# GpSimd's preparations for a second attention and a mixture of experts, placed between scalings of the first attention

### What does this kernel compute?

```python
x = x + L0_xattn(layernorm(x), ctx, ctx)      # 16 heads of 64, 128 context rows + 128 memory rows
x = x + L0_ffn(layernorm(x))                  # h = LN(x)*gamma + beta; h + 0.5*(silu(h@w1 + b1)@w2 + b2)
x = x + L1_xattn(layernorm(x), ctx)           # 16 heads of 8, softmax(q k^T / sqrt(8)) v, then @ Wo + bo
x = x + L1_ffn(x)                             # 8 experts, top 2, capacity 320, plus a shared expert
# L1_ffn: silu(x@sg) * (x@su) @ sd  +  the chosen experts' silu(xg@rg) * (xg@ru) @ rd, weighted, scattered back
```

### What was edited?

Seven things are done at once.

1. The selection tile, the zeros and the split of the shared expert's weights are made in pieces, one behind each of the scalings 8 to 15 of the first attention, instead of in one go in the feed-forward. The shared weights are loaded by SyncE during the first attention.
2. The split of the first two routed experts moves from the feed-forward to the start of the second attention, behind the first query transfers on GpSimd. Their raw weights use the buffer of the shared expert's raw weights.
3. k_blocks, q_blocks and v_wide are filled by transfers from a tile of zeros and one of ones during the feed-forward, not by GpSimd memsets at the start of the second attention. The keys of the first chunk are placed there too.
4. The query transfers of the second attention are issued by GpSimd, not by SyncE.
5. The output bias of the second attention is added to x by GpSimd ahead of the residual, not by VectorE behind it.
6. The transfer of sd (the shared expert's down weights) has a semaphore of its own, on which TensorE waits in the mixture.
7. Some buffers are allocated at other places and times.

```diff
@@ -232,6 +232,10 @@
 
 
 
+        m.ident = ident
+        prepare_second_attention(nc, m, lasting)
+        prepare_experts(nc, m, T, lasting)
+
         wq = sb("wq", [P, 2, HD], F32R)
         wk = sb("wk", [P, 2, HD], F32R)
         wv = sb("wv", [P, 2, HD], F32R)
@@ -338,6 +342,7 @@
             sp.dma_start(fs[0], T["L0_ffn_fc1_scales"].partition_broadcast(P)).then_inc(ffn_loaded, 16)
             sp.dma_start(fs[1], row(T["L0_ffn_fc2_scales"].rearrange("g d -> (g d)")).partition_broadcast(P)).then_inc(ffn_loaded, 16)
             next_context(rounds[0])
+            m.load_shared(sp)
             with sp.Fori(1, PAIRS - 2) as pair:
                 next_context(Round(pair))
 
@@ -390,14 +395,20 @@
                     chain.add(pool.tensor_tensor(w2f[:, :, :].rearrange("p t d -> p (t d)"), w_ffn[:, 1, :], fs[1], ALU.mult)).wait()
                 elif step == 5:
                     chain.add(pool.tensor_copy(w1f[:, 0, :], w_ffn[:, 0, :])).wait()
-                else:
+                elif step == 6:
                     pool.tensor_tensor(w1f[:, 1, :], w_ffn[:, 0, :], w1f[:, 0, :].bitcast(F32), ALU.subtract).then_inc(ffn_set, 1)
-
-            for quad in range(8):
+                    pool.memset(m.zeros[:], 0.0).then_inc(m.zeros_set, 1)
+                    pool.memset(m.ones[:], 1.0).then_inc(m.zeros_set, 1)
+                elif step < 12:
+                    m.build_select(pool, step - 7)
+                elif step < 15:
+                    m.split_shared(pool, step - 12)
+
+            for quad in range(16):
                 scale_probs(quad, quad % 2)
                 if quad:
                     weights_of_ffn(quad - 1)
-            with pool.Fori(4, 4 * PAIRS) as two:
+            with pool.Fori(8, 4 * PAIRS) as two:
                 for unit in range(2):
                     scale_probs(two * 2 + unit, unit)
 
@@ -922,10 +933,12 @@
         m.beta, m.bq1, m.mq, m.w1f, m.w2f = R_BE, R_QE, R_MQ, w1f, w2f
         m.b2_bc, m.wqe, m.k1T, m.v1, m.wo1 = b2_bc, wqe, k1T, v1, wo1
         m.bo1_bc = bo1_bc
-        prepare_second_attention(nc, m, lasting)
-        prepare_experts(nc, m, T, lasting)
+        m.late_buffers()
+        blocks_of_second = ExitStack()
+        prepare_blocks(nc, m, blocks_of_second)
         feed_forward(nc, m)
         second_attention(nc, m)
+        blocks_of_second.close()
         mixture(nc, m, T, out)
 
 
@@ -951,7 +964,10 @@
         n2_ready, h_full, h_copied, hT_ready = sem("f_n2_ready"), sem("f_h_full"), sem("f_h_copied"), sem("f_hT_ready")
         y_full, y_ready, z_full, z_read, chained = sem("f_y_full"), sem("f_y_ready"), sem("f_z_full"), sem("f_z_read"), sem("f_chained")
         with nc.Block() as block:
-            m.load_experts(block)
+            @block.sync
+            def _(sp):
+                m.load_experts(sp)
+                m.blank_blocks(sp)
 
             @block.tensor
             def _(pe):
@@ -1122,16 +1138,53 @@
     m.select = keep("select", [P, H, P], BF16)
     m.select_set = lasting.enter_context(nc.semaphore("select_set"))
 
-    def build(pool):
-
-        chain = Chain(pool, m.select_set)
-        chain.add(pool.memset(m.select[:], 0.0)).wait()
-        for part in range(3):
-            chain.add(pool.affine_select(out=m.select[:], in_=m.select[:], compare_op=ALU.not_equal, fill=1.0, base=-part * H,
-                                         pattern=[[-1, H], [0, P]], channel_multiplier=1)).wait()
-        chain.add(pool.tensor_copy(m.ident_b[:], m.ident[:])).wait()
+    def build(pool, step):
+
+        part = step - 1
+        if step == 0:
+            ins = pool.memset(m.select[:], 0.0)
+        elif part < 3:
+            ins = pool.affine_select(out=m.select[:], in_=m.select[:], compare_op=ALU.not_equal, fill=1.0, base=-part * H,
+                                     pattern=[[-1, H], [0, P]], channel_multiplier=1)
+        else:
+            ins = pool.tensor_copy(m.ident_b[:], m.ident[:])
+        ins.then_inc(m.select_set, 1)
+        pool.wait_ge(m.select_set, step + 1)
 
     m.build_select = build
+
+
+def prepare_blocks(nc, m, stack):
+
+    keep = lambda name, shape, dt=F32: stack.enter_context(nc.sbuf_tensor(name, shape, dt))
+    G, H = 4, 16
+    m.kc = keep("s_kc", [P, 2, G, 256], F32R)
+    m.k_blocks = keep("s_k_blocks", [P, 2, G, 4, P], F32R)
+    m.q_blocks = keep("s_q_blocks", [P, 2, G, 4, P], F32R)
+    m.v_wide = keep("s_v_wide", [P, 2, 2, H, 32])
+    m.blank = stack.enter_context(nc.semaphore("s_blank"))
+    m.keys_in = [[stack.enter_context(nc.semaphore(f"s_keys_in{parity}{b}")) for b in range(2)] for parity in range(2)]
+
+    def fill(sp, dst, src):
+        sp.dma_start(dst, src.rearrange("p (t d) -> p t d", t=1).to_broadcast([P, dst.shape[1], P])).then_inc(m.blank, 16)
+
+    def place_keys(sp, parity, b, batch):
+        S, DH = P, 8
+        keys = bass.ds(batch * S, S)
+        sp.dma_start(m.kc[:, parity, :, b * S:(b + 1) * S].bitcast(F32), m.k1T[:, :, keys].bitcast(F32)).then_inc(m.keys_in[parity][b], 16)
+        for j in range(4):
+            rows = slice(32 * j, 32 * j + 3 * DH)
+            sp.dma_start(m.k_blocks[rows, b, :, j, :].bitcast(F32), m.k1T[rows, :, keys].bitcast(F32)).then_inc(m.keys_in[parity][b], 16)
+
+    def blank_blocks(sp):
+        fill(sp, m.k_blocks[:].bitcast(F32).rearrange("p b g j s -> p (b g j) s"), m.zeros[:])
+        sp.wait_ge(m.blank, 16)
+        place_keys(sp, 0, 0, 0)
+        place_keys(sp, 0, 1, 1)
+        fill(sp, m.q_blocks[:].bitcast(F32).rearrange("p b g j s -> p (b g j) s"), m.zeros[:])
+        fill(sp, m.v_wide[:].rearrange("p a b h (x d) -> p (a b h x d)", d=32).rearrange("p (t d) -> p t d", d=P), m.ones[:])
+
+    m.blank_blocks, m.place_keys = blank_blocks, place_keys
 
 
 def second_attention(nc, m):
@@ -1154,16 +1207,13 @@
         xt = sb("s_xt", [P, 2, 2 * S], F32R)
         q1h = sb("s_q1h", [P, 2, 2, 256], F32R)
         q1T = sb("s_q1T", [P, 2, G, 256], F32R)
-        kc = sb("s_kc", [P, 2, G, 256], F32R)
+        kc, k_blocks, q_blocks, v_wide, blank, keys_in = m.kc, m.k_blocks, m.q_blocks, m.v_wide, m.blank, m.keys_in
         nmx = sb("s_nmx", [P, 2, 4, G])
         rest = sb("s_rest", [P, 2, H])
         parts = sb("s_parts", [P, 3, H], BF16)
         shift = sb("s_shift", [P, 2, S], BF16)
         pT = sb("s_pT", [P, 4, G * S])
 
-        k_blocks = sb("s_k_blocks", [P, 2, G, 4, S], F32R)
-        q_blocks = sb("s_q_blocks", [P, 2, G, 4, S], F32R)
-        v_wide = sb("s_v_wide", [P, 2, 2, H, 32])
         oT = sb("s_oT", [P, 4 * S])
         rec = sb("s_rec", [P, 2, H])
         at = sb("s_at", [P, 2, 2, D])
...
@@ -1197,26 +1247,7 @@
         with nc.Block() as block:
             @block.sync
             def _(sp):
-                def place_keys(parity, b, batch):
-
-                    keys = bass.ds(batch * S, S)
-                    sp.dma_start(kc[:, parity, :, b * S:(b + 1) * S].bitcast(F32), m.k1T[:, :, keys].bitcast(F32)).then_inc(keys_in[parity][b], 16)
-                    for j in range(4):
-                        rows = slice(32 * j, 32 * j + 3 * DH)
-                        sp.dma_start(k_blocks[rows, b, :, j, :].bitcast(F32), m.k1T[rows, :, keys].bitcast(F32)).then_inc(keys_in[parity][b], 16)
-
-                def place_queries(parity, b):
-                    for j in range(4):
-                        rows = slice(32 * j, 32 * j + 3 * DH)
-                        sp.dma_start(q_blocks[rows, b, :, j, :].bitcast(F32), q1T[rows, parity, :, b * S:(b + 1) * S].bitcast(F32)).then_inc(queries_in[b], 16)
-
-                sp.wait_ge(blank, 1)
-                place_keys(0, 0, 0)
-                place_keys(0, 1, 1)
-                sp.wait_ge(misc_done, 3)
-                sp.wait_ge(blank, 3)
-                place_queries(0, 0)
-                place_queries(0, 1)
+                place_keys = lambda parity, b, batch: m.place_keys(sp, parity, b, batch)
 
                 def chunk(c):
                     if c.last:
@@ -1230,11 +1261,6 @@
                     sp.wait_ge(shifted_full, c.pair * UNITS + 3)
                     place_keys(1 - c.parity, 1, c.pair * 2 + 3)
 
-                    sp.wait_ge(shifted_full, c.pair * UNITS + 5)
-                    place_queries(1 - c.parity, 0)
-                    sp.wait_ge(shifted_full, c.pair * UNITS + 8)
-                    place_queries(1 - c.parity, 1)
-
                 chunks(sp, chunk)
 
             @block.gpsimd
@@ -1243,19 +1269,38 @@
 
                     at_least(pool, values_full, used)
                     pool.tensor_copy(v_wide[:, parity, b, :, 0:DH], m.v1[:, bass.ds(batch, 1), :, 0:DH].rearrange("p a h d -> p (a h) d")).then_inc(v_ready, 1)
+
+                def place_queries(parity, b):
+                    for j in range(4):
+                        rows = slice(32 * j, 32 * j + 3 * DH)
+                        pool.dma_start(q_blocks[rows, b, :, j, :].bitcast(F32), q1T[rows, parity, :, b * S:(b + 1) * S].bitcast(F32)).then_inc(queries_in[b], 16)
+
```

(103 more changed lines are left out.)

### Where does the old version spend its time?

How to read it: one execution, slowest core, us unless ns; L and a number is a source line. 1 busy time by engine, 2 the same in 40 slices (tenths; PEclk the granted TensorE clock), 3 DMA queues, 4 the chain that set the end, 5 groups by cost and what they waited for, 6 DMA issues and landing times. The chain is left out here.

```text
span 830.4 us, 15792 instructions
## 1 busy us (share of the span) xinstructions
PE 664.6 (80%) x5534; PEld 552.3 (67%) x5534; DVE 509.2 (61%) x1341; ACT 348.9 (42%) x975; POOL 235.2 (28%) x202
## 2 busy tenths in 40 slices
PE   5696999999998989885448378798867693899985
PEld 5585877777787868774338345565646683788875
DVE  5577666666666666668597648677666631344343
ACT  2454465555656555643023135464432221444320
POOL 3064233333333333332560400000000274000472
PEclk8989999999999999997659769999985897699998
DMA  9000000000000000000510033333301002042144
GB/s 298 26 2 1 8 1 7 0 6 0 6 0 6 0 0 0 0 1 1 160 56 1 25 79 79 77 83 87 78 22 36 17 27 73 1 142 83 43 76 52
DMA packets 47164, 34.47 MB, mean 42 GB/s; under 512 B 4149, under 2 KB 42043, under 8 KB 47118
## 3 DMA queue, kind: packets, MB, share of 16 engines
q1 hardware_dynamic: 43902, 27.55, 12.2%
q0 software_dynamic: 2640, 5.08, 3.3%
q10 hardware_dynamic: 576, 1.25, 0.4%
HBM read 18.63 MB, written 5.77 MB: 29 GB/s over the span
## 5 line engine op out<-in xcount | busy, mean ns | idle before, releaser
L375 POOL TENSOR_TENSOR probs<-probs,rec 128x1024 f32<-128x1024 f32 x64 | 121.2, 1894 | 251.7 <-DVE rec L806 251.7
L454 ACT ACTIVATE probs<-psS,nmx 128x256 f32<-128x256 f32 x256 | 118.0, 473 | 117.1 <-DVE nmx L797 117.1
L797 DVE TENSOR_REDUCE nmx<-psS 128x4 f32<-128x1024 f32 x64 | 78.1, 1222 | 23.8 <-PE psS L589 23.4
L2108 DVE TENSOR_TENSOR m_a<-m_s,m_psU 128x256 f32<-128x256 f32 (+1 forms) x96 | 42.2, 443 | 66.9 <-ACT m_s L1921 66.8
L1921 ACT ACTIVATE m_s<-m_psG 128x256 f32<-128x256 f32 (+1 forms) x96 | 38.6, 402 | 94.7 <-PE m_psU L1835 94.7
L600 PE MATMUL psT<-ident,probs 128*128 128x128 f32 x512 | 70.6, 283 | 6.5 <-POOL probs L375 6.5
L589 PE MATMUL psS<-k,q 64*128 64x256 f32 x512 | 74.4, 411 | 0.0
L600 PEld LDWEIGHTS psT<-ident,probs 128*128 128x128 f32 x512 | 60.2, 146 | 8.5 <-POOL probs L375 8.3
L616 PE MATMUL psM<-probs,v 128*64 128x128 f32 x512 | 54.9, 293 | 9.5 <-ACT probs L464 9.5
L802 DVE COPY probs<-psT 128x512 f32<-128x512 f32 x64 | 44.1, 690 | 27.4 <-PE psT L600 27.2
L464 ACT COPY probs<-psT 128x512 f32<-128x512 f32 x64 | 37.6, 587 | 45.8 <-PE psT L600 45.5
(11 more groups left out here) (273 smaller groups left out, 1700.2 us busy)
## 6 DMA issues: line engine op xcount, KB each, us to landing
s_kc<-k1T SPq DMA_DIRECT2D x16, 256.0 KB
s_k_blocks<-k1T SPq DMA_DIRECT2D x64, 48.0 KB
s_q_blocks<-s_q1T SPq DMA_DIRECT2D x64, 48.0 KB
rgu_raw<-in_L_ffn_rg SPq DMA_DIRECT2D x8, 256.0 KB, 3.5
rgu_raw<-in_L_ffn_ru SPq DMA_DIRECT2D x8, 256.0 KB, 4.3
rd<-in_L_ffn_rd SPq DMA_DIRECT2D x8, 256.0 KB, 4.9
gathered<-zeros SPq DMA_DIRECT2D x1, 1280.0 KB
x<-in_x SPq DMA_DIRECT2D x4, 256.0 KB, 12.2
```

The source lines that it names most:

```text
L375: pool.tensor_tensor(part, part, rec[:, unit, :].rearrange("p (h k) -> p h k", k=1).to_broadcast([P, 4, 256]), ALU.mult).then_inc(probs_sc ...
L454: last = act.activation(pr[:, unit, r, i, :], psS[:, unit, r, 256 * i:256 * i + 256], ACT.Exp, bias=nmx[:, unit, h:h + 1], accum_out=total ...
L797: dve.tensor_reduce(nmx[:, unit, :], psS[:, unit, :, :].rearrange("p r (i k) -> p (r i) k", i=2), AX_X, ALU.max, negate=True).then_inc(max ...
L2108: dve.tensor_tensor(dst, s[:, k % 2, 0:n], psU[:, k % 2, 0:n], ALU.mult).then_inc(a_ready, 1)
```

### How long did it take before?

| what | before |
|---|---|
| time, median of 3 runs | 824.68 us (823.59 to 828.37) |
| time of the profiled execution | 832.13 us |
| its span in the trace | 830.4 us |
| busy: TensorE, VectorE, ScalarE, GpSimd | 664.6, 509.2, 348.9, 235.2 us |
| first attention ends, feed-forward begins | about 404 us |
| second attention begins | about 467.6 us |
| TensorE's wait for query transfers in the second attention, 500 to 620 us | 7.2 us in 5 places |

### What was expected?

VectorE was taken as the engine everybody waits for at the feed-forward's entry, slow there only while GpSimd works. Gains of 9 + 4 + 3 + 3 - 2 = 17 us gave a forecast of 808 us, range 798 to 817.

### What happened to the run time?

New time over old: 0.9747, so faster.

The changed kernel took 805.61 us (median of 4 runs, 801.77 to 808.04) beside 824.13 us (median of 4) of the kernel before on the same chip. The ratio estimated from the runs is 0.9747, with a 95% interval from 0.9708 to 0.9786 (the medians alone give 0.9775), so it is faster by 18 to 24 us. The forecast was 808 us.

A forecast was written before the change was run, and what follows sets the result against it.

The forecast's parts named there:

- GpSimd's work holds VectorE at the feed-forward's entry: Feed-forward entry: VectorE is slow only while GpSimd works; moving selection and shared split removes about 9 us, then some 4 more.
- The memsets at the second attention's entry cost 3 us: Second attention's entry: VectorE's first two scalings, 3.87 us beside memsets, should take about 0.6 us, 3 us less.
- The experts' splits, which the forecast charged with 2 us: First chunk of the second attention: the splits now run beside it and stretch VectorE; 2 us taken back.
- The relief of SyncE's queue: Second attention: query transfers hold SyncE 6.63 us per chunk; on GpSimd they leave room for keys, perhaps 3 us.
- The strongest way to be slower: Second attention: queries queued behind GpSimd's bias additions and splits arrive late, 4 us in seven chunks, about 837 us; slower 0.06.
- The bias addition leaves VectorE, off the path: Second attention: the output bias addition leaves VectorE, off the path, with no term in the sum.
- Selection and shared split cost nothing between the scalings of the first attention: First attention: selection and shared split go between scalings, where GpSimd is busy a third of the time; no cost charged.

### Why was the prediction right, and where its terms were not?

The forecast was 808 us, and 805.6 were measured. The direction and the mechanism in the feed-forward were right; two other terms were off by some 6 us or more, in opposite directions, and largely cancelled.

The main cause of the gain is twofold. In the feed-forward, VectorE no longer waits for GpSimd: that stage went from 63.4 to 49.4 us in the profiled executions, and with the selection tile and the shared split alone put back there it took 59.0 us. In the second attention, the query transfers no longer stand in SyncE's full queue: with them alone put back there, the kernel took 815.2 us, at a ratio of 0.987 to the kernel before where the change stands at 0.975.

1. *GpSimd's work holds VectorE at the feed-forward's entry; taking it away is worth 9 + 4 us.* Right. The stage became 14.0 us shorter. The four first scalings fell from 6.20 to 1.11 us, and with selection and shared split alone put back there they took 6.05 us and the stage 59.0 us. From the first chunk's scalings to the second's it was 11.6 us less (16.2 to 4.6), and from the second's to the third's 3.3 us less (11.6 to 8.3); the forecast's 9 us for the first chunk came from a later chunk, which has waits of its own. The Trainium skill, page "SBUF — State Buffer", section "Who interferes with whom", says that VectorE and GpSimd share a pair of ports under an exclusive lock, for which VectorE contends in some of its operations, scalings by tensor_scalar among them: whoever comes first keeps it for the whole instruction, and the other waits. The traces agree: a VectorE tensor_scalar on 12 columns took 1.71 us beside a GpSimd memset of 1.80 us, and 0.17 us without one.

2. *The memsets at the second attention's entry cost 3 us.* About right: the first two scalings took 0.82 us instead of 3.87, and from the stage's first VectorE operation to the first copy of a batch's split row maxima it took 16.9 us instead of 19.4. The experts' splits, which the forecast charged with 2 us, begin in that stretch; behind it VectorE's three first small operations on the maxima were stretched from 0.17 to 0.5 or 0.6 us each, 1.2 us together. Neither the blanking nor the experts' splits were tried by themselves, so the two terms are not shown one by one.

3. *The relief of SyncE's queue is worth perhaps 3 us over eight chunks.* The mechanism was right and the term too small by a factor of three: with the query transfers alone put back on SyncE the kernel lost some 10 us, and six chunks took 95.3 us, beside 86.4 us after and 97.5 us before the change. The forecast had read the issue time of the queries, 6.63 us, but not added up the queue: 2 x (0.68 + 3.6) us for keys and 6.6 us for queries are 15.2 us, in chunks of which four of six took 15.3 to 15.9 us. That queue set the pace of this stage, although TensorE was the busiest engine. TensorE's waits for queries, 6.4 us, show only part of it. Before, one wait of 3.1 us was in a chunk of 18.35 us in which the granted clock fell to 0.91, and another chunk took 17.16 us at 0.90; after, all six ran at 1.00. With the query transfers back on SyncE one chunk of 18.24 us at 0.91 came back.

4. *The strongest way to be slower: query transfers on GpSimd come late.* They did not. An issue took GpSimd 0.585 us (SyncE 0.78), a transfer landed 2.2 us behind its issue in the median, and TensorE waited for none. (The forecast's 837 us for this case sets 28 us against a gain of 16 us where its sum is 17; nothing hangs on it.) The Trainium skill, page "DMA: Bandwidth & Descriptors", section "SWDGE vs HWDGE vs iDMA", gives SyncE's hardware path the faster setup. For the time that the issuing engine is held, the measurement here is the other way round.

5. *The bias addition leaves VectorE, off the path.* Right: with it alone back on VectorE, six chunks took 86.35 us for 86.41, and the time could not be told from that of the change (ratio 0.977, interval 0.972 to 0.983).

6. *Selection and shared split cost nothing between the scalings of the first attention, where GpSimd is busy a third of the time.* This step failed. GpSimd did have the time, but VectorE paid: two of the eight pieces ran just while VectorE prepared xs, the normalised rows of the next pair. One held an operation for 1.71 us instead of 0.17, the other held xs for 1.88 us instead of 0.59, and behind each stood the row maxima on which the chain of scores, exponentials and scaling waits. The direct delays are 1.5 and 1.3 us, but the first attention lost 7.0 us (6.98 at its end, 6.99 between scalings 8 and 16), and 5.6 us between the same scalings in two other profiled executions with the pieces at these places, which differ from the changed kernel in the second attention alone. The rest went with a lower clock on TensorE. After the second delay TensorE stood idle for 2.29 us (1.00 us before), and its granted clock over that scaling's turn was 0.75, where it had been 1.00 before: products of 256 columns took 0.42 us for 0.28, and eight transposes 1.91 us for 1.04. After the first delay the granted clock was 0.69 in the profile of the change (0.81 before) but 0.92 in each of the other two executions, which is where the 7.0 and the 5.6 us part. With the same eight pieces behind scalings 9 to 12 and 14 to 17, both operations took 0.17 and 0.60 us, the stretch took 46.4 us as before the change, and the kernel took 799.5 us, a ratio of 0.968, some 6 us less.

So the forecast was near in part by luck: errors met. Its sum was 17 us; the query transfers were worth some 10 us where it had 3, and the two collisions cost some 6 us where it had none, which makes 18 us, and 18.5 us were measured between the medians. The profiled executions show the same by stages, with larger numbers, since the one before the change lay 8 us above its median: the second attention gave 16.2 us where the forecast had 4 in sum, the feed-forward 14.0 where it had 13, the mixture 0.9, and the first attention took 7.0 us where it had none, together 24.1 us of span. The step that failed was to look at GpSimd's idle time alone, after reading from the feed-forward that GpSimd's work costs VectorE.

### What carries over to other kernels?

Before work is moved to GpSimd "because it is idle there", look at what VectorE does in the same microseconds. The scalings, casts and subtractions of SBUF data shown here were held for up to about the length of GpSimd's instruction, one of them with 12 columns only. The row maxima read from PSUM kept their 1.22 us throughout, and four batch-norm statistics of SBUF data took 0.86 us beside a GpSimd subtraction (0.87 us with GpSimd idle). Where such work must go into a chain, place it beside stretches in which VectorE does what is not held; moving the pieces by a few slots was worth some 6 us here. Add up the issue times of a DMA queue over one turn of a loop and compare the sum with the turn: here a queue that was taken for 15.2 us of turns of 15.3 to 15.9 us cost some 10 us over the stage, although the waits that the profile names were 6.4 us in six turns.

### What did the runs show of the hardware?

- Eight 48 KB transfers within SBUF held SyncE for 6.63 us and GpSimd for 4.7 us; GpSimd's issues were the shorter ones, and none of the 64 took over 0.72 us.
- Filling 4 MB of SBUF from a small tile by two transfers took 13.8 and 10.2 us for 2 MB each, during which VectorE's scalings and subtractions in the feed-forward kept their undisturbed lengths (1.11 and 0.69 us).
